# Maxima transposed 128 columns wide, and new orders of the pieces of three interleaved chains

**Profile.** How to read it: one execution, slowest core, us unless ns; L and a number is a source line. 1 busy time by engine, 2 the same in 40 slices (tenths; PEclk the granted TensorE clock), 3 DMA queues, 4 the chain that set the end, 5 groups by cost and what they waited for, 6 DMA issues and landing times.

```text
span 2646.6 us, 76547 instructions
## 1 busy us (share of the span) xinstructions
PE 2209.2 (83%) x30410; PEld 1637.9 (62%) x30410; DVE 1917.4 (72%) x6077; ACT 1141.3 (43%) x2019; POOL 412.9 (16%) x706
## 2 busy tenths in 40 slices
PE   2557788988988888988988898898888898898867
PEld 1335566766666666666666676666666666666655
DVE  4464778787777878787777878777787878777444
ACT  0242544545354443544454454535444354444221
POOL 2121202112111111112120211211111111210000
PEclk9777789898989988898998989898998889898677
DMA  4000000000000000000000000000000000000000
GB/s 107 7 5 7 1 14 6 10 10 2 14 7 14 6 14 6 8 8 6 14 6 14 6 10 10 2 14 7 14 6 14 6 8 8 6 4 6 4 5 5
DMA packets 64090, 27.95 MB, mean 11 GB/s; under 512 B 32600, under 2 KB 62624, under 8 KB 63728
## 3 DMA queue, kind: packets, MB, share of 16 engines
q1 hardware_dynamic: 57120, 20.88, 3.1%
q10 hardware_dynamic: 6608, 1.92, 0.3%
HBM read 18.60 MB, written 4.19 MB: 9 GB/s over the span
## 4 chain that ended last, share of the span: by engine, by line
issue 62%; PE 15%; POOL 10%; DVE 8%; ACT 3%; SPq 1%; POOLq 0%; DMA 0%; DVEq 0%; ACTq 0%
POOL prod L574 2%; POOL rs L527 2%; PE PB L1652 2%; PE PC L1876 2%; POOL room_seg L560 1%; DVE bh L1079 1%; POOL dp L548 1%; POOL dp L552 1%; PE PB L1743 1%; PE PA L1482 1%; DVE h L759 1%; POOL ctxTB L600 1%; POOL acc L612 1%; POOL xb L582 1%; SPq L455 1%
## 5 line engine op out<-in xcount | busy, mean ns | idle before, releaser
L1876 PE MATMUL PC<-mw,room_hidden 128*128 128x128 f32 x2048 | 260.9, 281 | 1.4 <-DVE acc L1205 1.3
L1876 PEld LDWEIGHTS PC<-mw,room_hidden 128*128 128x128 f32 x2048 | 241.4, 193 | 11.7 <-issue 6.0
L1031 DVE TENSOR_REDUCE nmx<-PB 128x16 f32<-128x1024 f32 x128 | 156.5, 1223 | 72.1 <-PE PB L1688 71.6
L1357 ACT ACTIVATE room_turn<-PB 128x512 f32<-128x512 f32 x256 | 138.9, 595 | 118.3 <-PE PB L1711 117.5
L1743 PEld LDWEIGHTS PB<-Vx,room_turn 128*64 128x64 f32 x4096 | 145.4, 151 | 69.1 <-ACT room_turn L1357 42.9
L1205 DVE SCALAR_TENSOR_TENSOR acc<-PC,cwt,acc 128x128 f32<-128x128 f32 x512 | 143.8, 344 | 50.1 <-PE PC L1876 49.4
L1743 PE MATMUL PB<-Vx,room_turn 128*64 128x18 f32 x4096 | 158.2, 222 | 23.2 <-ACT room_turn L1357 23.2
L527 POOL TENSOR_TENSOR rs<-var,mhalf 128x8 f32<-128x8 f32 (+1 forms) x64 | 75.5, 1179 | 577.3 <-DVE var L867 347.2
L1414 ACT ACTIVATE room_hidden<-PC,mb 128x512 f32<-128x512 f32 x128 | 87.7, 685 | 113.0 <-PE PC L1850 112.3
L1353 ACT ACTIVATE shift<-PB 16x256 bf16<-16x256 bf16 x128 | 47.9, 374 | 201.9 <-PE PB L1694 201.4
L1701 PE MATMUL PB<-shift,pick 80*128 80x256 bf16 x512 | 81.4, 283 | 51.8 <-ACT shift L1353 51.8
(11 more groups left out here) (363 smaller groups left out, 5323.7 us busy)
## 6 DMA issues: line engine op xcount, KB each, us to landing
xin<-in_x_dram SPq DMA_DIRECT2D x16, 256.0 KB, 3.2
ctxn<-in_ctx_dram SPq DMA_DIRECT2D x16, 256.0 KB, 2.8
out_dram<-acc SPq DMA_DIRECT2D x16, 256.0 KB, 3.8
idsb<-in_itok_BxS_dram SPq DMA_DIRECT2D x32, 64.0 KB, 2.7
maskE<-in_mask_Bx1xSxS_ff_dram SPq DMA_DIRECT2D x16, 128.0 KB, 3.3
room_seg<-in_L_ffn_W_dram SPq DMA_DIRECT2D x1, 1024.0 KB, 8.1
w_in<-in_L_attn_W_in_dram SPq DMA_DIRECT2D x1, 274.0 KB, 2.8
w1m<-in_L_attn_mlp_w_dram ACTq DMA_DIRECT2D x1, 256.0 KB, 5.3
```

Of the source, the lines that this page charges most:

```text
L1031: v.tensor_reduce(nmx[:, t % 2, :], PB[:, :, :].rearrange("p k (a s) -> p (k a) s", s=S), AX.X, ALU.max, negate=True).then_inc(sig("shift_ ...
L1357: act.activation(PT[:, t % 2, q, :, :].rearrange("p a s -> p (a s)"), PB[:, q, :], ACT.Exp).then_inc(sig("PT_ready"), 1)
L1876: ins = mm(PC[:, 2, tile(t)], hid[:, e % 2, c_, tile(t)], mw2[:, 2 * e + c_, :], start=(c_ == 0), stop=(c_ == 1))
```

**Old kernel.**

| | value |
|---|---|
| median of three runs | 2651.2 us |
| the profiled execution's own time | 2648.69 us |
| its span, first to last instruction | 2646.6 us |
| TensorE matmuls (PE) busy | 2209.2 us, 83% |
| TensorE weight loads (PEld) busy | 1637.9 us, 62% |
| VectorE (DVE) busy | 1917.4 us, 72% |
| ScalarE (ACT) busy | 1141.3 us, 43% |
| GpSimd (POOL) busy | 412.9 us, 16% |
| mean granted clock of TensorE | 0.881 of full speed |

**Task.**

```python
x = x + L0_attn(layernorm(x))     # a state-space block (scan over time, gated), then an MLP 128-512-128
x = x + L0_xattn(layernorm(x))    # windows of 3 context rows, two small softmaxes
x = x + L0_ffn(layernorm(x))      # quantized linear layers 128-512-128 with GELU
x = x + L1_attn(layernorm(x))     # below
x = x + L1_xattn(layernorm(x))    # 16 heads of depth 8 over the context, plus a bias of zeros
x = x + L1_ffn(layernorm(x))      # 8 experts 128-256-128, the best 2 of each token

def causal_attn(q, k, v):                       # 16 heads of depth 8
    scores = einsum('bthd,bshd->bhts', q, k) / sqrt(8)
    scores = where(tril, scores, -inf)
    return einsum('bhts,bshd->bthd', softmax(scores), v)
# L1_attn: qkv from x; ctx = causal_attn(q, k, v); q2 = conv1d(ctx, 3 taps); out = causal_attn(q2, k, v) @ out_w.T
```

**Modification.** The tile `shs`, which holds the two halves of the negated maxima, grows from 16 to 128 columns per transpose, zeros but for columns 64 to 80. The transposed result then fills all 128 partitions of its bank in place of partitions 64 to 80 alone, and those 16 hold what they held. GpSimd fills `shs` with zeros once. The order of the pieces is new on all four engines, in the loop, in the fill ahead of it and in the drain behind it; no order gains or loses a letter. The orders of TensorE and VectorE in the loop are shown.

```diff
 ORDER = {
...
-    "vector": ("BACBAACBBBACAAABACBCAAAABABCACBCCAABACCCBCBCCAABCACABBBCCBCBCCCBACBAACCCBACBCAACABCCBAAACC"
-               "AAAAAACACABAACCAC"),
...
-    "tensor": ("CCBABBABACAABCBBCBCAABBCCABACBABBCBACBCCBBACABCCBAABBACBCCBCBCCABBABBBCACBBCBACBCACBBCCBCB"
-               "ACABCCBCBABAACACABCBCBACAACCAAAAAC"),
...
+    "vector": ("BABCACBBAAABCAABACBAAACABABCACCBCAABACCCBBCCCBACAACBBABCCBCBCCACBACBACCACBCBACACABCCAABACC"
+               "AACCAAACAACAACAB"),
...
+    "tensor": ("CCBABABAABCBACBBBCACBABACBABCACBBCBACBCCBBACABCBACBABACBCBCACBCCBBAABBBCCBCBACBACCBCBBCCBA"
+               "BACBCBCCBAAAABCACBCCBCCBACAAAAACAA"),
...
-        shs = sb("shs", [P, 2, 2, 2, 8], bf16)
+        shs = sb("shs", [P, 2, 2, P], bf16)
...
+            pool.memset(shs[:, :, :, :], 0.0)
...
-                    hi = shs[:, t % 2, :, 0, :].rearrange("p c (m h) -> p c m h", h=2)
-                    lo = shs[:, t % 2, :, 1, :].rearrange("p c (m h) -> p c m h", h=2)
+                    hi = shs[:, t % 2, :, S:S + 8].rearrange("p c (m h) -> p c m h", h=2)
+                    lo = shs[:, t % 2, :, S + 8:S + 16].rearrange("p c (m h) -> p c m h", h=2)
...
-                            ins = tr(PB[S:SHR, 0, S * cc:S * cc + S].bitcast(bf16),
-                                     shs[:, t % 2, cc, :, :].rearrange("p s m -> p (s m)"), identb[:, :])
+                            ins = tr(PB[:, 0, S * cc:S * cc + S].bitcast(bf16), shs[:, t % 2, cc, :], identb[:, :])
```

More of the change, by code:

```diff
@@ L44 @@
 ORDER = {
-    "pool": "BAACBAAABAACCAAA",
-    "vector": ("BACBAACBBBACAAABACBCAAAABABCACBCCAABACCCBCBCCAABCACABBBCCBCBCCCBACBAACCCBACBCAACABCCBAAACC"
-               "AAAAACACABAACCAC"),
-    "scalar": ("CBABAAAACBABBAACABBCACCBBACCABBACCCBBACCAAABABCCCBBCBABBABBCABACBCACBACABCACBBCACACBAAABAA"
+    "pool": "BAACAAAABABCCAAA",
+    "vector": ("BABCACBBAAABCAABACBAAACABABCACCBCAABACCCBBCCCBACAACBBABCCBCBCCACBACBACCACBCBACACABCCAABACC"
+               "AACCAAACAACAACAB"),
+    "scalar": ("CBABAAAABBCABACABBAACBCCBACACBBACCCBABCCAABAACBCCBBCABABBBBCBCAABCCACAABBCACBBACACCAAABBAA"
                "ACAA"),
-    "tensor": ("CCBABBABACAABCBBCBCAABBCCABACBABBCBACBCCBBACABCCBAABBACBCCBCBCCABBABBBCACBBCBACBCACBBCCBCB"
-               "ACABCCBCBABAACACABCBCBACAACCAAAAAC"),
[L52 to L59, removed]
+    "tensor": ("CCBABABAABCBACBBBCACBABACBABCACBBCBACBCCBBACABCBACBABACBCBCACBCCBBAABBBCCBCBACBACCBCBBCCBA"
+               "BACBCBCCBAAAABCACBCCBCCBACAAAAACAA"),
+    "fill_pool": "BAAAAAABABAAA",
+    "fill_vector": "BABABAABBAABAABAAAABABABABAABBABAABABBBBABAABAAABABAAAAAAAAABAAABAB",
+    "fill_scalar": "BABAAABBABAABBAAABBAABBABBAAABAABBBAABBBAABBABABABABABAAAABAAAABBA",
+    "fill_tensor": ("BBABABAABABBBBABAABABABBBBABBABABAABBABBABABBABBBAABBBBBBAABBAABAAABBBAAAAABAABAB"),
+    "drain_pool": "BCBCBC",
+    "drain_vector": "BBCCBCBBBCCBCCCCBBCCBCBCCBCBCCBCCBBCBCBCCCBCCCBCBCCCCBCBCBCCBCCCB",
+    "drain_scalar": "CBBBCBBCCBCBCCCBBCCCBBCCBBCCBCBCBCBBBBCBBCCCBBCCBBCCBBCCBB",
+    "drain_tensor": ("CCBBBCBBCBCCBBCCBCBCBCBCCBBBBCBBCCBCBCBCBCBCBCBCCBBCBBCBCCCBCBCBCBCBCBCBCBCBBCBCBCBCBCCB"),
 }
```

**Predicted.** TensorE was taken as the nearest thing to a bound, 88% busy from 230 to 2420 us. Wide transposes (10 us) and orders (15 us) gave 2651 - 10 - 15 = 2626 us, between 2580 and 2668 us.

**Effect.** Slower: a run takes 1.3% more time than it did.

| | before | after |
|---|---|---|
| median of four runs | 2648.59 us | 2684.2 us |
| lowest and highest | 2635.71, 2658.03 | 2677.08, 2687.39 |
| ratio to before (95% interval) | | 1.0132 (1.0099 to 1.0164) |
| the profiled execution's own time | 2648.69 us | 2687.39 us |

What follows compares the result with a forecast made beforehand.

Steps and rivals of the forecast that it cites:

- The wide transposes give back some 10 us.: Weight loader ahead of the transposes: if the narrow tile causes its 16.9 us pause, the wide one returns some 10 us.
- Placing like sizes side by side may save a quarter, 14 us.: Weight load of the narrow score matmuls: 57.6 us idle in 128 places, a quarter of it, 14 us, perhaps saved.
- the 15 us that the forecast took off for the orders: New interleaving of pieces: 14 us from like sizes side by side plus a little from filled waits, estimated at 15 us.
- The waits they can fill are small each.: Waits that the new orders can fill: 34.8, 24.1, 23.2 and 21.4 us, with a little more won from them.
- The way to a slower kernel: Chain served late: VectorE's 71.6 us score wait and copies behind lengthen 35 us, 2676 us; slower by over 1%: 0.14.
- around 0.9: Granted clock in the stretch from 230 to 2420 us, which holds most of the loop; no term in the sum.

**Why the prediction was wrong.**

The prediction was 2626 us, 25 us faster than before; the kernel became about 35 us slower (ratio 1.0132).

**The main cause.** The new orders make TensorE wait where it did not, and they bring it more time at half clock. With the new orders alone, and the transposes narrow as before, the ratio to the kernel before was 1.0117 (1.0092 to 1.0143), as large as with the whole change. Two parts of it were found and taken out. The first is the end of the loop, where the next turn needs `xB`, the result of chain A from which chain B starts, and `cx`, the last normalized attention result of chain B. There TensorE runs the last quantized matmuls behind the last expert ones, and VectorE makes `xB` and the last `cx` only after it has waited 2.44 us for the expert result; the end of each turn is 2.0 us longer (12.2 against 10.2 us). The second lies 84 to 92 us into the turn, behind several short waits: the clock falls to 1.2 GHz in 10 of 13 turns (in the other three it falls at 118 to 126 us), where matmuls start 0.43 us apart in place of 0.22. With TensorE's idle time ahead of that place filled, the turns without extra time at half clock took 151.6 to 151.8 us, against the 153.6 us that the change took most often. In all, TensorE spends about 32 us of a turn at half clock in place of 26. With the end of the loop put back alone the ratio was 1.0056, with the idle time filled by unused transposes alone 1.0071, and with both 0.9897 (0.9863 to 0.9930): 2628.16 us, every turn 150.2 us long. Turns of the kernel before in which the clock did not fall take 150.0 to 150.5 us, so beside these two costs the change won nothing in a turn.

**"The wide transposes give back some 10 us."** The pause was named rightly in part, and the consequence was wrong. The weight loader's unexplained pause ahead of the transposes fell from 16.9 to 0.2 us in the change, but to 7.4 us with the wide transposes alone and to 6.5 us with the new orders alone. With the wide transposes and the old orders the best turns took 150.1 us, where those of before took 150.0 to 150.5. TensorE's saved 0.6 us in a turn became waiting. The forecast took time off TensorE for time off the kernel, in a loop where TensorE stands at the end of every turn for what VectorE makes. That kernel was even slower than before, ratio 1.0064, with the extra time at half clock in 9 of 13 turns.

**"Placing like sizes side by side may save a quarter, 14 us."** The pause ahead of the narrow score matmuls went from 57.6 to 59.6 us. Nothing was saved there, and this was nearly all of the 15 us that the forecast took off for the orders.

**"The waits they can fill are small each."** The list of waits was read as what could be won, and not as what could grow. TensorE's wait for `fh`, which chain B makes first in the turn from `xB`, grew from 34.8 to 45.7 us, and where it had stood 23.1 us at the turn of the loop without a releaser it now waits 33.8 us for `cx`; that for the shift fell from 51.8 to 26.0 us. Both that grew stand at the end of the loop, where nothing of another chain is left to run.

**The way to a slower kernel** was a chain served late, at 2676 us. It was the right kind, but put on the wrong wait: VectorE's for the scores went down, from 71.6 to 68.9 us. That its time came near the measured 2684 us is luck, as the 35 us that it added were taken from that wait.

**The clock** was read as one number, "around 0.9", and not as something that the change moves; the sum put it at nothing. The four slow turns of the kernel before, 153.3 to 153.4 against 150.0 to 150.5 us at a granted clock of 0.90 against 0.92, already showed the price of more time at half clock, some 3 us for 6.8 us of it. What TensorE did in the 18 us ahead of 84 us into the turn is shown by three rows: after the change, where the clock then falls; in a turn of before where it does not; and with the end put back and the idle filled, where it does not either.

```profile
1761.00:1779.00 18.00, 14.18 (x190) 11.15 (x186) 14.59 (x55) 6.70 (x14) 4.71 (x4) 1.00 0.10 23
1580.00:1598.00 18.00, 14.33 (x209) 11.19 (x209) 13.18 (x62) 8.38 (x18) 2.34 (x3) 1.00 0.10 24
1572.50:1590.50 18.00, 16.03 (x197) 12.57 (x196) 14.54 (x59) 6.92 (x15) 4.71 (x4) 1.00 0.11 24
```

TensorE is busy 14.18, 14.33 and 16.03 us of them. The Trainium skill, on "TensorE: Matmul & The Clock Gate", section "What's actually happening", says that the throttled clock is the default and that activity releases it. The runs with the idle time filled agree with it: in all 13 turns of each the clock held at 84 to 92 us.

**What stays open.** Why the clock falls in one turn and not in the next at almost the same busy share (14.18 against 14.33 us) was not settled, nor why the wide transposes bring more falls in the old orders and not in the new. That a wait is gone does not yet hold the clock: with one piece of TensorE moved so that two waits of 0.69 us ahead of that place went, the clock still fell there and again later, and the ratio was 1.0221. What a move costs also depends on the rest: with the end of the loop alone changed in the kernel before the ratio was 1.0249, more than with the whole change, and with the narrow transposes and all the moves but that end it was 1.0086. Whether the kernel before would gain from the same filling was not tried, so it is not shown that the filling makes up only for what the new orders cost.

**What to carry to other kernels.**

When pieces of several chains are reordered on engines that run in order, look first at the end of the loop: what the next turn needs first (`xB`, `cx`) must not stand behind a result that nobody waits for (the last accumulation). Compare the turns of a loop with one another, their length beside their granted clock, since turns with the same instructions that differ by 3 us show a clock on the edge, and a reorder that adds short waits can push every turn over it, as here: the clock fell at 84 to 92 or 118 to 126 us of the turn in 13 of 13 turns after the change, against 4 of 13 before. A piece that TensorE does faster gave nothing back here, as TensorE waited at the end of the turn for VectorE all the same.

**What the runs showed of the hardware.**

- The lengths of a turn came in steps: all 26 turns read of the kernels before and after take 150.0 to 150.5, 153.3 to 154.1 or 156.3 to 156.6 us, at granted clocks of 0.91 to 0.92, 0.90 and 0.88 to 0.90, and none lies between. In the variants others occur, such as 151.0 us with the end put back and 154.8 us with the new orders alone.
- More TensorE work made a kernel faster: 256 unused transposes (30,666 matmuls in place of 30,410), and with the end of the loop put back the time fell from ratio 1.0056 to 0.9897.
- With both costs taken out the runs also became steady: 2626.55 to 2628.65 us where every turn has the same clock, against 2642.34 to 2665.26 us for the kernel before on the same chip.
- Moving a few letters at the end of two strings of the kernel before cost 2.5%, more than the 2.0 us of waiting in a turn (1.3%) that they added.
